# Early fusion block on one core: general fills in a new order, an eight-chunk relu buffer, weight preparation on other engines

## The diff under test

The order of the general fills is new, and with it the bank of each. The relu buffer has eight chunks instead of four. Both normalizations on ScalarE stand ahead of the step's general fills, the last square ahead of the step's exponentials, and VectorE's first norm one step later. The ternary weights are made by GpSimd, four chunks at the end of iteration -1, four at the head of iteration 0, and the projection's behind the low parts; ScalarE copies the transposed weights. VectorE's wait for the broadcast rows moves to the first take of v.

```diff
 GENERAL = {
-    0: [("xt0", "next"), ("pv3", "prev"), ("y2", "late")],
-    1: [("xt1", "next"), ("otok3", "prev")],
+    0: [("xt0", "next"), ("pv3", "prev"), ("xt1", "next")],
+    1: [("y2", "late"), ("otok3", "prev")],
     2: [("mt1", "own"), ("qk0", "next"), ("ont1", "prev")],
-    3: [("qk1", "next"), ("proj0", "prev")],
-    4: [("proj1", "prev"), ("qk2", "next")],
+    3: [("qk1", "next"), ("proj0", "prev"), ("proj1", "prev")],
+    4: [("qk2", "next")],
     5: [("pv0", "own"), ("mt2", "own")],
-    6: [("otok0", "own"), ("qk3", "next")],
-    7: [("x2t0", "prev"), ("v01", "next"), ("x2t1", "prev")],
+    6: [("x2t0", "prev"), ("qk3", "next")],
+    7: [("x2t1", "prev"), ("v01", "next"), ("otok0", "own")],
     8: [("ffn0", "prev"), ("ffn1", "prev")],
     9: [("pv1", "own"), ("ffn2", "prev"), ("mt3", "own")],
-    10: [("otok1", "own"), ("ffn3", "prev"), ("v2", "next")],
-    11: [("ffn4", "prev"), ("ffn5", "prev")],
-    12: [("ffn6", "prev"), ("ffn7", "prev")],
-    13: [("ont0", "own"), ("pv2", "own"), ("mt0", "next")],
-    14: [("otok2", "own"), ("y0", "prev")],
+    10: [("ffn3", "prev"), ("ffn4", "prev")],
+    11: [("otok1", "own"), ("ffn5", "prev"), ("v2", "next")],
+    12: [("ffn6", "prev"), ("ffn7", "prev"), ("ont0", "own")],
+    13: [("pv2", "own"), ("mt0", "next")],
+    14: [("y0", "prev"), ("otok2", "own")],
     15: [("y1", "prev")],
 }
-        relu_T = sb("relu_T", [P, 4, S])
+        relu_T = sb("relu_T", [P, NM, S])
@@ GpSimd
+            def ternary(dst, below, w, half, i):
+                pool.tensor_scalar(below, w[:, i, :], half[:, 1, i:i + 1], None, ALU.is_lt)
+                pool.tensor_scalar(dst, w[:, i, :], half[:, 0, i:i + 1], None, ALU.is_gt).then_inc(ternary_step, 1)
...
+                return pool.tensor_tensor(dst, dst, below, ALU.subtract).then_inc(ternary_step, 1)
+            def ternary_fc(chunks):
+                for m in chunks:
...
+                    ternary(tern, ternary_rows[:, (2 + m % 2) * D:(3 + m % 2) * D], w1_nat, half1, m)
...
+                    pool.tensor_tensor(tern, tern, w1_nat[:, m, :], ALU.subtract).then_inc(ternary_step, 1)
...
+                    pool.tensor_tensor(w1_nat[:, m, :], w1_nat[:, m, :], tern, ALU.add).then_inc(ternary_step, 1)
...
+            def ternary_proj():
+                pool.wait_ge(half2_ready, 1)
+                for c in range(NC):
+                    pool.wait_ge(ternary_step, steps[0])
+                    ternary(w2_nat[:, c, :], ternary_rows, w2_nat, half2, c)
...
+                if has("weights", it):
+                    ternary_fc((4, 5, 6, 7))          # head of iteration 0
...
+                if has("weights", it):
+                    ternary_proj()                    # after low_part(nxt, 1)
...
+                if isinstance(it, int) and it == -1:
+                    pool.wait_ge(half1_ready, 1)
+                    ternary_fc((0, 1, 2, 3))          # ahead of make_rstd(0, it + 2)
@@ ScalarE, body
+                    if s == 13 and has("prev", it):
+                        square(it, 6)
                     for what, t, k in UNITS[second]:
                         if what == "exp" and (got := exp_of(it, p)):
                             exps(*got, t, k, second)
-                    if s in SQUARE_STEPS and has("prev", it):
-                        square(it, SQUARE_STEPS[s])
+                    if s in (10, 12) and has("prev", it):
+                        square(it, 2 * s - 20)
+                    if s == 5 and has("prev", it):
+                        wait_alone(act, stored, it * 32)
+                        normalize(1, x2, h_mid, it - 1, x2_ready)
+                    if s == 14 and has("load", it):
+                        normalize(0, xn, h_new, it + 2, xn_ready)
                     for name, part in GENERAL[s]:
                         if has(part, it):
                             take_general(name, it)
-                    if s == 5 and has("prev", it):
-                        wait_alone(act, stored, it * 32)
-                        normalize(1, x2, h_mid, it - 1, x2_ready)
                     if s == 8 and has("load", it):
                         abs_edges(it + 2)
-                    if s == 14 and has("load", it):
-                        normalize(0, xn, h_new, it + 2, xn_ready)
+                    if s == 11 and has("prev", it):
+                        square(it, 2)
+                    if has("weights", it):
+                        prepare_weights(s)            # w1T high part and w2T copies, from VectorE
@@ VectorE
-                if s == 10:
+                if s == 3:
                     ternary_scale(w2_nat[:, :, :], HID, scale2, half2)
...
-                if s in (12, 13):
-                    step(ternary_sign(w2_nat[:, s - 12, :], ternary, w2_nat, half2, s - 12))
...
-                        if s == 12:
+                        if s == 13:
                             wait_alone(dve, tokens_ready, it + 3)
                             wait_alone(dve, texts_loaded, (it + 3) * 16)
                             layer_norm(0, h_new, it + 2)
                     if isinstance(it, int) and it == -1:
-                        ternary_fc(s)
+                        if s == 4:
+                            dve.wait_ge(ffn_loaded, 16 * 6)
+                            ternary_scale(w1_nat[:, :, :], D, scale1, half1)
+                            dve.sem_inc(half1_ready, 1)
...
-            dve.wait_ge(rows_ready, 2)
             iterations(dve, body)
```

More of the change, by code:

```diff
@@ L68 @@
            14: ["w2t0", "w2t1"], 15: ["w2t2", "w2t3"]}
-SQUARE_STEPS = {10: 0, 11: 2, 12: 4, 13: 6}
 USES = [use for s in range(STEPS) for use in GENERAL[s] + [(name, "weights") for name in WEIGHTS.get(s, ())]]
@@ L236, in early_fusion_kernel @@
         relu_flat = relu_T[:, :, :].rearrange("p a b -> p (a b)")
-        ternary = relu_flat[:, 0:HID]
+        ternary_rows = relu_flat[:, 0:HID]
         low_v = relu_flat[0:RANK, HID:HID + D]
@@ L296, in early_fusion_kernel @@
         x2T_high = sem("x2T_high")
+        w1T_high = sem("w1T_high")
+        half1_ready = sem("half1_ready")
+        half2_ready = sem("half2_ready")
+        ternary_step = sem("ternary_step")
         squared = sem("squared")
@@ L487, in low_squares @@
                     wait_alone(pool, square_high, (it - 1) * 2 + m // 4 + 1)
-                pool.tensor_tensor(act_T[1][:, m:m + 2, :], relu_T[:, m % 4:m % 4 + 2, :],
+                pool.tensor_tensor(act_T[1][:, m:m + 2, :], relu_T[:, m:m + 2, :],
                                    act_T[0][:, m:m + 2, :].bitcast(F32), ALU.subtract).then_inc(squares_ready, 1)
@@ L522, in low_part @@
                                    ALU.subtract).then_inc(low_part_ready, 1)
+            steps = [0]
+            def ternary(dst, below, w, half, i):
+                pool.tensor_scalar(below, w[:, i, :], half[:, 1, i:i + 1], None, ALU.is_lt)
+                pool.tensor_scalar(dst, w[:, i, :], half[:, 0, i:i + 1], None, ALU.is_gt).then_inc(ternary_step, 1)
+                steps[0] += 1
+                pool.wait_ge(ternary_step, steps[0])
+                steps[0] += 1
+                return pool.tensor_tensor(dst, dst, below, ALU.subtract).then_inc(ternary_step, 1)
+            def ternary_fc(chunks):
+                for m in chunks:
+                    tern = ternary_rows[:, (m % 2) * D:(m % 2 + 1) * D]
+                    ternary(tern, ternary_rows[:, (2 + m % 2) * D:(3 + m % 2) * D], w1_nat, half1, m)
+                    pool.wait_ge(ternary_step, steps[0])
+                    pool.tensor_tensor(tern, tern, w1_nat[:, m, :], ALU.subtract).then_inc(ternary_step, 1)
+                    steps[0] += 1
+                    pool.wait_ge(ternary_step, steps[0])
+                    pool.tensor_tensor(w1_nat[:, m, :], w1_nat[:, m, :], tern, ALU.add).then_inc(ternary_step, 1)
+                    steps[0] += 1
+            def ternary_proj():
+                pool.wait_ge(half2_ready, 1)
+                for c in range(NC):
+                    pool.wait_ge(ternary_step, steps[0])
+                    ternary(w2_nat[:, c, :], ternary_rows, w2_nat, half2, c)
+                pool.wait_ge(ternary_step, steps[0])
+                pool.sem_inc(w2_ready, 1)
             def body(it):
@@ L631, in take_general @@
                 if kind == "ffn" and n % 2 == 0:
-                    if not (isinstance(it, int) and it == 1 and n < 4):
-                        wait_alone(act, squares_ready, (it - 1) * 4 + n // 2 - 1)
-                    take(name, it, relu_T[:, n % 4, :], func=ACT.Relu)
+                    if not (isinstance(it, int) and it == 1):
+                        wait_alone(act, squares_ready, (it - 1) * 4)
+                    take(name, it, relu_T[:, n, :], func=ACT.Relu)
             def square(it, m):
@@ L640, in square @@
                 step_taken(act, f"ffn{m + 1}", it)
-                two_chunks = relu_T[:, m % 4:m % 4 + 2, :]
+                two_chunks = relu_T[:, m:m + 2, :]
```

(45 more changed lines are left out.)

## The program it belongs to

```python
def reference(x, txt, ...):                      # 32 images, S = 333 rows of D = 256
    h = tok(x)                                   # clip(|x[r,c]-x[r+1,c+1]| + |x[r,c+1]-x[r+1,c]|, 0, 1)
    h = concatenate([h, txt], axis=1)            # 256 + 77 rows
    h = h + attention(layernorm(h))              # 16 heads of 16, softmax(qk/4 - slope*|i-j|), out projection
    h = h + ffn(layernorm(h))
    return h

def ffn(x):                                      # hidden 1024, low rank 16
    h = bitlinear(x, w_fc) + gate * (x @ v.T @ fast_b.T @ u.T)
    r = maximum(h, 0.0)
    return bitlinear(r * r, w_proj)

def bitlinear(x, w):                             # ternary weights, one scale per row
    scale = clip(mean(abs(w), axis=1, keepdims=True), 1e-05, None)
    tern = clip(round(w / scale), -1.0, 1.0)
    return x @ ((w + (tern - w)) * scale).T
```

## Baseline

| | |
|---|---|
| median of 3 runs | 1986.96 us (1985.84 to 1991.76) |
| profiled execution, its own time | 1989.58 us |
| its span | 1987.5 us, granted clock 0.988 on the mean |
| TensorE busy (matmul) | 1775.2 us, 89% of the span |
| VectorE busy | 1275.3 us, 64% |
| ScalarE busy | 1130.7 us, 57% |
| GpSimd busy | 820.7 us, 41% |

### Profiler output for the unedited kernel

The page is one execution under the profiler, slowest core; times in us unless marked ns, Lnnn a source line. Parts: engine busy times, 40 slices in busy tenths (PEclk is TensorE's granted clock), DMA queues, the critical chain, the costliest instruction groups (busy, mean ns, idle before and its releaser), DMA issues.

```text
span 1987.5 us, 51570 instructions
## 1 busy us (share of the span) xinstructions
PE 1775.2 (89%) x15606; PEld 1392.5 (70%) x15606; DVE 1275.3 (64%) x2732; ACT 1130.7 (57%) x2657; POOL 820.7 (41%) x722
## 2 busy tenths in 40 slices
PE   3679999999999999999999999999999999999985
PEld 2357777777777777777777777777777777777764
DVE  4677666666666666766666666666666666666641
ACT  1136556566655656665565666556566656656551
POOL 5034444344444434444443444444344444434312
PEclk9989999999999999999999999999999999999996
DMA  3112222212222221222222122222212222221210
GB/s 111 53 40 79 77 83 66 77 49 78 81 75 81 67 76 49 78 81 75 82 67 76 50 78 81 74 82 67 76 50 77 81 74 82 67 76 50 70 37 14
DMA packets 169073, 138.43 MB, mean 70 GB/s; under 512 B 29673, under 2 KB 160283, under 8 KB 169019
## 3 DMA queue, kind: packets, MB, share of 16 engines
q1 hardware_dynamic: 169040, 138.00, 21.6%
HBM read 22.73 MB, written 10.91 MB: 17 GB/s over the span
## 4 chain that ended last, share of the span: by engine, by line
PE 47%; DVE 19%; issue 14%; ACT 10%; POOL 7%; DVEq 1%; SPq 0%; DMA 0%; ACTq 0%; POOLq 0%
PE bank L1068 25%; PE slot L1019 10%; DVE row_max L784 6%; PE bank L1040 6%; ACT probsT L613 4%; PE slot L1021 3%; POOL act_T_low L488 3%; DVE stats L789 2%; DVE x2T_low L778 2%; ACT x L649 2%; POOL var_eps L474 2%; PE bank L1060 2%; POOL rstd L477 1%; ACT o_normT_high L581 1%; ACT relu_T L644 1%
## 5 line engine op out<-in xcount | busy, mean ns | idle before, releaser
L784 DVE TENSOR_REDUCE row_max<-slot 128x2 f32<-128x666 f32 (+1 forms) x768 | 630.7, 844 | 239.5 <-PE slot L1021 238.9
L613 ACT ACTIVATE probsT<-slot 128x333 f32<-128x333 f32 (+1 forms) x1536 | 580.7, 444 | 320.3 <-PE slot L1021 320.2
L1021 PEld LDWEIGHTS slot<-diagonal,ident_bf 128*128 128x128 bf16 (+1 forms) x3072 | 325.6, 106 | 126.4
L1021 PE MATMUL slot<-diagonal,ident_bf 128*128 128x128 bf16 (+1 forms) x3072 | 408.3, 214 | 0.0
L1019 PE MATMUL slot<-k_aug,q_aug 105*128 105x333 bf16 (+1 forms) x1536 | 355.9, 313 | 53.1 <-ACT probsT L613 37.8
L1019 PE MATMUL slot<-q_aug,k_aug 108*128 108x333 bf16 (+1 forms) x1536 | 352.5, 311 | 6.4 <-DVE row_max L784 6.4
L488 POOL TENSOR_TENSOR act_T_low<-relu_T,act_T_high 128x666 fp32r<-128x666 f32 x128 | 206.1, 1611 | 282.9 <-DVE act_T_high L912 192.0
L1040 PE MATMUL bank<-probsT,v_sb 128*32 128x333 f32 (+1 forms) x3072 | 243.9, 450 | 0.6 <-DVE w1T_low L691 0.5
L514 POOL TENSOR_TENSOR qk<-qk,qk_parts 128x666 f32<-128x666 f32 x64 | 93.7, 1464 | 301.0 <-DVE qk_parts L875 301.0
L1068 PE MATMUL bank<-w2T,act_T_high 128*128 128x256 f32 (+1 forms) x768 | 195.4, 293 | 19.5 <-POOL act_T_low L488 18.9
L1068 PE MATMUL bank<-x2T_high,w1T_high 128*128 128x334 f32 x512 | 177.9, 347 | 11.8 <-DVE x2T_low L778 10.3
(11 more groups left out here) (125 smaller groups left out, 3310.8 us busy)
## 6 DMA issues: line engine op xcount, KB each, us to landing
q_aug<-qk_parts SPq DMA_DIRECT2D x768, 41.6 KB, 2.2
k_aug<-qk_parts SPq DMA_DIRECT2D x768, 41.6 KB, 2.2
v_sb<-v_next SPq DMA_DIRECT2D x32, 768.0 KB, 4.1
h_old<-h_bias SPq DMA_DIRECT2D x32, 384.0 KB, 2.7
imgA<-x_dram SPq DMA_DIRECT2D x32, 256.0 KB, 3.9
out_dram<-x SPq DMA_DIRECT2D x32, 256.0 KB
imgB<-x_dram SPq DMA_DIRECT2D x32, 128.0 KB, 3.6
imgB<-x_dram SPq DMA_DIRECT2D x32, 112.0 KB, 2.8
```

Of the source, the lines that this page charges most:

```text
L613: last = act.activation(probsT[0:rows(t), h % RING, t, :], slot[k][0:rows(t), i, 0:S], ACT.Exp, scale=slope(h))
L784: dve.tensor_reduce(row_max[0:rows(t), (p // 2) % 2, t, 2 * (p % 2):2 * (p % 2) + 2], slot[k][0:rows(t), :, 0:S], AX.X, ALU.max).then_inc( ...
L1021: last = pe.matmul(slot[k][0:rows(t), i, here], ident_bf[0:rows(t), 0:rows(t)], diagonal[0:rows(t), int(what == "exp"), 0:rows(t)], start= ...
```

## On the chip

The kernel now needs 1.2% more time.

| | before | after |
|---|---|---|
| median | 1989.36 us (4 runs) | 2013.91 us (4 runs, 2007.85 to 2022.55) |
| profiled execution, its own time | 1989.58 us | 2015.58 us |
| span, granted clock on the mean | 1987.5 us, 0.988 | 2013.8 us, 0.970 |
| TensorE busy | 1775.2 us | 1778.2 us |
| VectorE busy | 1275.3 us | 1242.5 us |

The change makes the kernel slower by a ratio of 1.0125 (95% interval 1.009 to 1.016). GpSimd's sum of an output with h_mid happens once per image and marks the iterations. Of the 26.3 us that the span grew, the stretch to the first sum gave 5.9 us back (210.93 to 205.07), the next 28 iterations cost 37.0 us (1623.9 to 1660.9), and the tail gave 4.8 us back.

The account below looks back on a forecast made before the run. TensorE was taken to set the loop's pace, waiting some 4 of 58.3 us per iteration. Loop changes summed to about nothing (within 15 us over 31 iterations) and the start won 12 us, giving 1975 us, from 1950 to 1998.

Parts of the forecast that it names:

- The two new waits: In the loop on TensorE: x2t0 for pv0's bank, about 2.6 us, and v2 for otok1's bank, about 1.1 us.
- the wait ahead of x2t0: In step 6, x2t0 needs pv0's bank, emptied after the normalization: about 2.6 us, replacing 1.2 + 0.9 + 0.3.
- v2's behind the split of the maxima: v2 needs otok1's bank, emptied behind the split of the row maxima: wait grows from 0.4 to about 1.1 us.
- the sum in the loop: Waits won and added per iteration: about nothing, within half a microsecond; over 31 iterations, within 15 us.
- the 0.9 us behind the second x2 transpose: TensorE's old loop wait for the second x2 transpose, 0.9 us, which x2t0's new wait was to replace.
- The strongest way to slower: In the loop, both new waits a microsecond longer, 31 times, against 12 us won: about 2015 us; slower by over 0.3%: 0.18.
- the 12 us (7, 2 and 3): Start gain: 7 us from ternary work leaving VectorE, 2 from the postponed broadcast-row wait, 3 from next iteration's copies and signs.
- the ternary chunks on GpSimd would delay the next scale and shift: At the start, four of eight ternary chunks delay GpSimd's next scale and shift, so 7 us was counted there.

## Looking back

### Why the prediction was wrong

**Main cause.** The change moves the transpose of the second norm's output (x2t0) one step ahead. There the bank that it writes to, which ScalarE empties only behind that normalization, comes free 2.4 us late in every iteration, and TensorE stands still in one piece. The transpose's input is hardly earlier: with the normalization put back behind pv0 and mt2 the hole was still 2.3 us. Behind that hole the granted clock falls to half (0.50) in 12 of 28 iterations, which costs up to 2.7 us each, 26 us in all. The longer waits at full clock add 11 us, and the start and the tail give 11 us back: the span went from 1987.5 to 2013.8 us, the median from 1989.4 to 2013.9 us. With 11 matmuls in the hole whose result is thrown away the same kernel took 1991.7 us, with no fall of the clock in the loop: what makes it fall is TensorE standing still.

**The two new waits were right.** The prediction put the wait ahead of x2t0 at 2.6 us (2.4 measured) and v2's behind the split of the maxima at 1.1 us (1.3 measured), and said that the sum in the loop would be about nothing, within half a microsecond an iteration. At full clock an iteration went from 58.0 to 58.4 us, inside that bound. One term was counted out that stayed: the 0.9 us behind the second x2 transpose, which x2t0's wait was to replace. otok0 now waits 0.8 us at full clock for the bank of that same transpose.

**The step that failed** was to add waits as if a microsecond of TensorE's waiting cost the same wherever it stood. Before, about 4 us an iteration were spread over seven holes, none over 1.3 us in the loop, and the clock never fell there. Now 4.7 us at full clock hold one hole of 2.4 us, and it fell. The term for this was left at nothing; it measured 26 us. Without it the waits (11 us) and the gains of start and tail (11 us) would have cancelled, and the time would have stayed near the 1987 us of before, inside the range of 1950 to 1998 us. The mean granted clock (0.988 to 0.970) and the busy share (89 to 88%) hardly show this; the time from one output sum to the next does. The kernel before with nothing but the x2 transposes a step ahead and the normalization ahead of pv0 and mt2 took 2073.9 us, and 2017.0 us with that hole filled by matmuls.

The Trainium skill, page "TensorE: Matmul & The Clock Gate", section "HAM oscillation — how this bites in real kernels", describes the pattern: matmul bursts with waits between them go back to the lower clock round after round. The traces agree, at 0.50 behind the holes, but here it was 12 rounds of 28 and not every one.

**The strongest way to slower** was named with about the right time, 2015 us, and the wrong mechanism: both new waits would come out a microsecond longer. They did not, so the number was luck. Nor does it follow from its own terms: two microseconds 31 times less 12 us, on 1987 us, is 2037 us, and one microsecond for both together is 2006.

**The start was sized fairly.** 12 us were forecast. With the new start alone (ternary weights on GpSimd, weight copies on ScalarE, the later wait for the broadcast rows) the first output came 10.2 us earlier, and the whole kernel took 1979.1 us, 8 us less than before. In the changed kernel it came only 5.9 us earlier; there TensorE's clock stayed at about half until 104 us, which cost 4 us against two kernels with the same start. The parts of the 12 us (7, 2 and 3) were not measured one by one. The forecast that the ternary chunks on GpSimd would delay the next scale and shift held: TensorE waited 8.4 us there for the second image's normalized tokens. To remove that wait gave 2.3 us, which the scatter of the runs does not tell from nothing.

**What the change was good for.** With the x2 transposes and the second normalization back in their places the rest of the change took 1964.1 us. With otok1 and v2 back in step 10 too it took 1937.1 us, since v2's wait fell from 1.3 to 0.4 us. With the second normalization moved behind the exponentials of step 6, and scale and shift ahead of two ternary chunks, it took 1899.9 us, 4.5% below the kernel before.

**Left open**: what decides in which iterations the clock falls. The falls are no scatter: six came every fourth iteration, the next six directly one after another. With the normalization put back behind pv0 and mt2 the hole was 2.3 us instead of 2.4, and there were 5 falls instead of 12. Whether several short holes close together would bring the clock down like one long one was not tried.

### What to carry to other kernels

When a fill is moved ahead on the engine that sets the pace, look up when its input is ready, and weigh the longest single hole by itself, not only the sum of the waits: TensorE can pay for one long hole a second time, by the clock. Compare the time from one iteration's marker to the next over the whole loop; iterations of two lengths point to the clock where a mean does not. A task that waits for a late input goes behind the work that is ready: moving the normalization behind one step's exponentials was worth 35 us. And look at what else runs at the new place: putting VectorE's split of the maxima behind that step's takes cost 35 us, and there its last piece ran into a sum on GpSimd and took 1.5 us instead of 0.17 in every iteration.

### What the runs showed of the hardware

TensorE's clock fell behind holes of 2.3, 2.4 and 2.5 us (in 5, 12 and 24 of 28 iterations), each time to 0.50; the loops whose longest hole was 0.8 to 1.4 us kept the full clock. Matmuls whose result is thrown away kept it up.

At the start the low clock cost nothing in one stretch and 4 us in the next. The changed kernel, the one with the filled hole and the one with the normalization behind pv0 and mt2 do the same work up to 112 us. From 42 to 70 us, where GpSimd was busy for 26.5 of 28 us and TensorE waited 8.2 to 8.8 us for the second image's tokens, the clocks were 0.56, 1.00 and 0.56, and the transposes of those tokens began at 69.5, 69.2 and 69.6 us. From 84 to 104 us, where TensorE was busy for most of the time, they were 0.55, 0.83 and 0.83, and the transposes of the first attention output (oT) began at 110.2, 106.0 and 105.7 us. The kernel with the filled hole lost as much again behind that, with three falls of its clock from 112 to 166 us, so the first sums came at 205.1, 204.2 and 199.4 us. The rows are of the changed kernel and the filled one (length, busy us of TensorE, its weight loads, VectorE, ScalarE and GpSimd, then the granted clock):

```profile
84.00:104.00 20.00, 19.38 (x92) 12.59 (x93) 10.40 (x22) 6.10 (x15) 4.25 (x4) 0.55 0.27 83
84.00:104.00 20.00, 17.72 (x121) 11.72 (x121) 12.18 (x25) 8.08 (x20) 5.90 (x6) 0.83 0.36 112
```

A VectorE operation (128x12, one tile less another) that began while a sum of 1.85 us ran on GpSimd ended 0.02 to 0.04 us behind that sum, in 29 of 29 iterations; where no such sum ran it took 0.17 us.
